# Graph network in one launch: W tiles' slots rotated by two, record loads in two pieces, layer matmuls in seven equal shares

**Profiler page.** How to read it: one execution, slowest core, us unless ns; L and a number is a source line. 1 busy time by engine, 2 the same in 40 slices (tenths; PEclk the granted TensorE clock), 3 DMA queues, 4 the chain that set the end, 5 groups by cost and what they waited for, 6 DMA issues and landing times.

```text
span 915.3 us, 19703 instructions
## 1 busy us (share of the span) xinstructions
PE 827.3 (90%) x5447; PEld 610.7 (67%) x5447; DVE 529.0 (58%) x2141; ACT 473.9 (52%) x1903; POOL 423.9 (46%) x431
## 2 busy tenths in 40 slices
PE   5676599999989989899798969997999999999997
PEld 3235388899879988788787968984444445444444
DVE  7988689999979978878677858953000004000002
ACT  1102699999979978777677858951000102000001
POOL 1677777777777777777777777000000000000000
PEclk9855699999999999988988979998999999999999
DMA  8599756567656666556556654465888886888862
GB/s 318 172 356 352 234 148 196 160 189 208 196 148 195 182 199 171 166 165 167 163 162 183 183 151 149 149 239 202 289 301 305 294 294 216 302 308 288 298 254 71
DMA packets 155613, 199.64 MB, mean 218 GB/s; under 512 B 117918, under 2 KB 122317, under 8 KB 149106
## 3 DMA queue, kind: packets, MB, share of 16 engines
q1 hardware_dynamic: 125864, 138.31, 48.3%
q10 hardware_dynamic: 16330, 45.80, 13.7%
q0 software_dynamic: 13312, 14.48, 5.3%
HBM read 118.83 MB, written 78.68 MB: 216 GB/s over the span
## 4 chain that ended last, share of the span: by engine, by line
PE 39%; POOL 27%; issue 17%; DVE 7%; DMA 6%; SPq 2%; ACT 0%; POOLq 0%; DVEq 0%; ACTq 0%
PE acc L963 30%; POOL records L504 27%; DMA records<-stage 3%; DMA stage<-metaX 2%; PE acc L891 1%; PE acc L852 1%; PE acc L768 1%; PE acc L769 1%; PE acc L834 1%; DVE arena L1101 1%; PE acc L896 1%; DVE arena L1040 1%; DVE z_sb L1358 1%; DMA rec<-records 1%; DVE stats L1118 1%
## 5 line engine op out<-in xcount | busy, mean ns | idle before, releaser
L504 POOL DMA_INDIRECT records<-stage x416 | 419.5, 1008 | 149.8 <-issue 122.3
L891 PE MATMUL acc<-ohw,ohd 128*128 128x128 f32 (+1 forms) x1300 | 278.2, 297 | 0.0
L963 PE MATMUL acc<-arena,ohd 128*128 128x512 f32 (+1 forms) x700 | 270.7, 549 | 5.1 <-issue 5.1
L654 ACT ACTIVATE arena<-acc 128x256 f32<-128x256 f32 (+1 forms) x625 | 239.1, 383 | 54.9 <-PE acc L896 40.1
L1215 DVE TENSOR_SCALAR ohd<-iotaD,rec 128x128 f32<-128x128 f32 x650 | 201.9, 311 | 83.9 <-PE acc L896 40.7
L896 PE MATMUL acc<-rec,ohs 128*128 128x66 f32 x1300 | 229.4, 259 | 0.0
L963 PEld LDWEIGHTS acc<-arena,ohd 128*128 128x128 f32 x700 | 126.0, 191 | 149.8 <-issue 149.6
L891 PEld LDWEIGHTS acc<-ohw,ohd 128*128 128x128 f32 x1300 | 209.7, 201 | 0.0
L896 PEld LDWEIGHTS acc<-rec,ohs 128*128 128x128 f32 x1300 | 207.8, 201 | 0.3
L608 ACT ACTIVATE ohw<-ohs,rec 128x128 f32<-128x128 f32 x450 | 182.6, 406 | 28.8 <-DVE ohs L1216 28.8
L1216 DVE TENSOR_SCALAR ohs<-iotaF,rec 128x128 f32<-128x128 f32 x650 | 194.6, 299 | 0.0
(11 more groups left out here) (179 smaller groups left out, 447.6 us busy)
## 6 DMA issues: line engine op xcount, KB each, us to landing
arena<-wmat SPq DMA_DIRECT2D x50, 1562.5 KB, 7.2
wmat<-arena ACTq DMA_DIRECT2D x72, 390.5 KB
rec<-records SPq DMA_DIRECT2D x24, 884.0 KB, 5.3
records<-rec SPq DMA_DIRECT2D x19, 884.0 KB, 5.9
stage<-in_edge_attr_dram SPq DMA_DIRECT2D x103, 128.0 KB
wmat<-arena ACTq DMA_DIRECT2D x24, 391.0 KB
records<-stage POOLq DMA_INDIRECT x416
records<-rec ACTq DMA_DIRECT2D x6, 884.0 KB, 9.0
```

Of the source, the lines that this page charges most:

```text
L504: pool.indirect_dma_start(out=records[:, :], out_offset=bass.IndirectOffsetOnAxis(ap=stage[0:n, k, c, REC:ROW].bitcast(I32), axis=0), in_= ...
L654: act.activation(rows[:, par, :, at:at + n], work[j % 2][:, 0:2 * P].rearrange("p (m n) -> p m n", m=2)[:, :, 0:n], ACT.Copy)
L891: pe.matmul(b[:, P:P + n], ohd[:, s, :], ohw[:, s, P - n:P], start=True, stop=(j < TC - 1), skip_group_check=True)
L963: mm = pe.matmul(acc[:, lo:hi], hslot[:, k, :], wslot[:, k, lo:hi], start=first, stop=False, skip_group_check=True)
```

**Starting point.**

- time, median of 3: 919.06 us (918.99 to 919.25)
- the profiled execution: 917.35 us, its span 915.3 us
- TensorE (PE) busy: 827.3 us, 90% of the span
- VectorE, ScalarE, GpSimd busy: 529.0, 473.9, 423.9 us
- mean granted TensorE clock: 0.927 of full speed
- DMA: 199.64 MB, mean 218 GB/s
- chain that ended last: PE 39%, POOL 27%, issue 17%, DVE 7%, DMA 6%
- build of the tiles: until about 602 us
- projections of layer 0: about 607 to 622 us
- two convolutions: 627 us to the end

**Reference program.**

```python
h = relu(layernorm(x))                      # 3125 x 128
hl = h @ W_lin + b_lin                      # layer 0
msg = hl[dst] + edge_attr @ W_edge + b_edge # 53125 x 128
x = x + relu(segment_sum(msg, src))

h = relu(layernorm(x))                      # layer 1
w = concat(edge_weight, ones)               # loops added
dinv = rsqrt(segment_sum(w, row))           # 0 where the degree is 0
def gcn_conv(h, W, b):
    return segment_sum((dinv[row] * w * dinv[col])[:, None] * (h @ W)[col], row) + b
x = x + gcn_conv(relu(gcn_conv(h, W1, b1)), W2, b2)
```

**Patch.** Three things. The slot of W tile c moves on by two, so that tiles 0 and 1 of the first convolution go to slots 2 and 3; their loads are issued once the row before the last is summed and stored, ahead of the last row's store; tile 2 goes to slot 0 after the last C row is used, tile 3 to slot 1 after the last W row is stored. Every load of a tile's records is two transfers, columns 0 to 5 and 6 to 25, with a semaphore each, where it was one for tiles 0 to 23 and four for tile 24. The convolutions' matmuls, and the copies of their sums, cover seven shares of 447 columns (the last 443), each at the start of a PSUM bank, where it was six of 512 and one of 53; a projection waits for the share that holds its last column.

```diff
@@ -211,7 +211,7 @@
         stage_in = [sem(f"stage_in{k}") for k in range(NSTG)]
         scattered = [sem(f"scattered{k}") for k in range(NSTG)]
         rec_in = [sem(f"rec_in{k}") for k in range(NREC)]
-        last_in = [sem(f"last_in{k}") for k in range(3)]
+        rec_rest = [sem(f"rec_rest{k}") for k in range(NREC)]
         ohd_ready = sem("ohd_ready")
         ohw_ready = sem("ohw_ready")
         built = sem("built")
@@ -262,7 +262,7 @@
         WEIGHED = range(2, TC, 3)
         BY_ACT = TC - len(WEIGHED)
         STORES = 4
-        LOADS = ((0, 5), (5, 12), (12, 19), (19, TC))
+        LOADS = ((0, 6), (6, TC))
         EDGE_ADDS = (4, 8, 12, 16, 20)
         FROM = 3
         ADD = 1
@@ -284,6 +284,8 @@
             return ap.bitcast(BF16).rearrange("p (n h) -> p n h", h=2)[:, :, 1]
 
         banks = [(b * BANK, min(NP, (b + 1) * BANK)) for b in range(NB)]
+        SHARE = -(-N // NB)
+        shares = [(b * BANK, b * SHARE, min(N, (b + 1) * SHARE) - b * SHARE) for b in range(NB)]
 
         def columns_of(t):
 
@@ -307,7 +309,7 @@
 
         def slot_of(r, c):
 
-            return (c + r * T) % 4
+            return (c + r * T + 2) % 4
 
         def sorted_fits(eng):
 
@@ -405,7 +407,8 @@
                         all_zeroed(sp)
                     sp.wait_ge(rec_free, t + 1)
                     at = records[bass.ds(t * (P * TC), P * TC), :].rearrange("(p j) r -> p j r", p=P)
-                    sp.dma_start(rec[:, m, :, :], at).then_inc(rec_in[m], 16)
+                    for done, (lo, hi) in zip((rec_in[m], rec_rest[m]), LOADS):
+                        sp.dma_start(rec[:, m, lo:hi, :], at[:, lo:hi, :]).then_inc(done, 16)
 
                 def tile_records(t, m):
                     first, end = unit(t), unit(t + 1)
@@ -434,25 +437,38 @@
                         stage_load(UNITS - 1, k, last=(k == NSTG - 1))
                     with sp.If(end == n + 1):
                         load_records(T - 2, (T - 2) % NREC)
-                last = records[(T - 1) * P * TC:T * P * TC, :].rearrange("(p j) r -> p j r", p=P)
-                sp.wait_ge(rec_free, T)
-                for n, (lo, hi) in enumerate(LOADS):
-                    sp.dma_start(rec[:, (T - 1) % NREC, lo:hi, :], last[:, lo:hi, :]).then_inc(
-                        last_in[n - 1] if n else rec_in[(T - 1) % NREC], 16)
-
-
+                load_records(T - 1, (T - 1) % NREC)
+
+                def load_weights(r, q, c):
+                    k = slot_of(r, c)
+                    sp.dma_start(wslot[:, k, 0:N], wmat[bass.ds(q * (4 * P) + c * P, P), :]).then_inc(w_in[k], 16)
+
+                def reload(r):
+                    def load(q, c):
+                        sp.wait_ge(w_used, q * 4 + (c + 1 + r * T))
+                        load_weights(r, q, c)
+                    return load
+
+                sp.wait_ge(row_summed, T + 1)
+                sp.wait_ge(w_out[1], 16 * STORES * (T // 2))
+                sp.wait_ge(w_out[0], 16 * STORES * (T // 2))
+                for c in range(2):
+                    load_weights(0, 0, c)
                 sp.wait_ge(row_ready, T)
                 for n in range(STORES):
                     cols = slice(n * N // STORES, (n + 1) * N // STORES)
                     sp.dma_start(wmat[(T - 1) * P:NP, cols], rows[:, 0, 1, cols]).then_inc(w_out[0], 16)
                 sp.wait_ge(sum_done, 1)
+                load_weights(0, 0, 2)
                 sp.wait_ge(w_out[0], 16 * STORES * (T // 2 + 1))
-                for r in range(2):
-                    def load_weights(q, c):
-                        k = slot_of(r, c)
-                        sp.wait_ge(w_used, q * 4 + (c + 1 + r * T))
-                        sp.dma_start(wslot[:, k, 0:N], wmat[bass.ds(q * (4 * P) + c * P, P), :]).then_inc(w_in[k], 16)
-                    weight_tiles(sp, load_weights)
+                load_weights(0, 0, 3)
+                reload(0)(0, 4)
+                with sp.Fori(1, (T - 5) // 4) as q:
+                    for c in range(1, 5):
+                        reload(0)(q, c)
+                for c in range((T - 5) // 4 * 4 + 1, T):
+                    reload(0)(0, c)
+                weight_tiles(sp, reload(1))
             with sp.Else():
                 all_zeroed(sp)
                 for k in range(NSTG):
@@ -595,6 +611,12 @@
                     hi = min(hi, N)
                     act.activation(dstT[0:n, OFF + lo:OFF + hi], acc[0:n, lo:hi], ACT.Copy).then_inc(sum_copied, 1)
 
+            def copy_shares(r):
+
+                for b, (to, at, n) in enumerate(shares):
+                    act.wait_ge(sum_done, r * NB + b + 1)
+                    act.activation(sumT[:, OFF + at:OFF + at + n], acc[:, to:to + n], ACT.Copy).then_inc(sum_copied, 1)
+
             fast = sorted_fits(act)
             with act.If(fast):
                 act.sem_inc(rec_free, NREC)
@@ -734,7 +756,9 @@
                         return a[:, bass.ds(t, 1), :].rearrange("p a f -> p (a f)")
 
                     weight_tiles(act, scale_rows)
-                copy_sums(2 + r, sumT, P)
+                    copy_shares(2 + r)
+                with act.Else():
+                    copy_sums(2 + r, sumT, P)
 
         @block.tensor
         def _(pe):
@@ -952,15 +976,14 @@
 
                         k, t = slot_of(r - 1, c), q * 4 + c
 
-                        before_ = (r - 1) * len(range(k, T, 4))
+                        before_ = (r - 1) * sum(slot_of(0, a) == k for a in range(T))
                         pe.wait_ge(w_in[k], q * 16 + 16 * (c // 4 + 1 + before_))
                         pe.wait_ge(h_ready, t + (1 + (r - 1) * T))
-                        for b, (lo, hi) in enumerate(banks):
-                            hi = min(hi, N)
+                        for b, (to, at, n) in enumerate(shares):
                             first = isinstance(q, int) and t == 0
                             if first:
                                 pe.wait_ge(rows_done, (r - 1) * NB + b + 1)
-                            mm = pe.matmul(acc[:, lo:hi], hslot[:, k, :], wslot[:, k, lo:hi], start=first,
+                            mm = pe.matmul(acc[:, to:to + n], hslot[:, k, :], wslot[:, k, at:at + n], start=first,
                                            stop=False, skip_group_check=True)
                             if isinstance(q, int) and t == T - 1:
                                 mm.then_inc(sum_done, 1)
@@ -976,7 +999,7 @@
                     pe.wait_ge(z_ready, r + 1)
                     chunk_sums(r + 1)
                 for g in range(NB):
-                    pe.wait_ge(sum_copied, (r + 1) * NB + g + 1)
+                    pe.wait_ge(sum_copied, (r + 1) * NB + min(NB, ((g + 1) * BANK - OFF - 1) // SHARE + 1))
                     project(r, g)
 
         @block.vector
@@ -1205,12 +1228,9 @@
                 def one_hots(q, u):
                     m, j, s = (u // TC) % NREC, u % TC, u % 4
                     r = rec[:, m, j, :]
-                    if isinstance(q, int) and q * NREC + u // TC == T - 1:
-                        for n, (lo, _) in enumerate(LOADS[1:]):
-                            if j == lo:
-                                dve.wait_ge(last_in[n], 16)
-                    elif j == 0:
-                        dve.wait_ge(rec_in[m], q * 16 + (16 + 16 * (u // (NREC * TC))))
+                    if j in (LOADS[0][0], LOADS[1][0]):
+                        part = rec_rest[m] if j else rec_in[m]
+                        dve.wait_ge(part, q * 16 + (16 + 16 * (u // (NREC * TC))))
                     dve.wait_ge(built, q * (NREC * TC) + (u + 1))
                     dve.tensor_scalar(ohd[:, s, :], iotaD[:, :], r[:, DE + 3:DE + 4], None, ALU.is_equal)
                     ins = dve.tensor_scalar(ohs[:, s, :], iotaF[:, :], r[:, DE + 2:DE + 3], None, ALU.is_equal)
```

**Outcome.** Change in run time: -1.0%.

The changed kernel takes 908.9 us, median of 4 runs (906.75 to 910.87), against 919.02 for the kernel before beside it; the ratio is 0.9897, 95% interval 0.9874 to 0.9920. So it is 7 to 12 us faster, where 16 were forecast. Its median lies just under the upper edge of the range of 897 to 909; the ratio taken on the 919.06 us that the forecast started from gives 909.6 us, just above it. The profiled execution took 910.87 us, its span 908.9 us.

The account below looks back on a forecast made before the run. Prediction: GpSimd's scatter queue sets the pace until about 571 us, and in the layers TensorE never waits. Terms of 2.5, 6.5 and 7 us sum to 16 us off 919.06, giving 903 us, range 897 to 909.

Parts of the forecast that it names:

- The shares: Convolution matmuls: fourteen passes of 447 columns take 5.22 to 5.26 us a tile, saving 0.14 us 50 times, 7 us.
- The start: First convolution's first matmul: loading tiles 0 and 1 some 7 us earlier removes 5.0 us idle and 1.5 us slow start, 6.5 us.
- it is the W tile that is missing: Before the first convolution's first matmul: TensorE's 5.05 us idle is a wait for the W tile; earlier loads remove 5.0 us.
- The slow start: First convolution's first seven passes: 4.99 us instead of 3.0 at a lowered clock; most of it goes with the idle time, 1.5 us.
- The records: Last step behind the scatters: with the first 6 of 26 columns landing alone, the first one-hot comes about 2.5 us earlier.
- The rival: GpSimd's scatters: two smaller record transfers per tile slow their pace by 4%, 22 us, giving 925 us; slower had chance 0.02.
- the copies of the sums by shares stay hidden behind the projections: At a layer's end: copying the sums by shares stays hidden behind the projections; no saving or cost was put on it.

Follow-up runs that it names:

- a second comparison: The changed kernel as it is, run once more on one chip with the kernel before: 910.82 against 919.21 us, ratio 0.9904 (0.9879 to 0.9928).

**Why the prediction was right in its direction, wrong in the mechanism of the start and too high in its size.**

The change makes the kernel about 9 us faster (919.02 to 908.9 us, ratio 0.9897; a second comparison 0.9904). The main cause is the equal shares: alone they take the kernel to 912.27 from 917.88 us, ratio 0.9932, because a pass of 53 columns cost 0.11 us instead of its columns' 0.04, and 100 of them lay on a path where TensorE never waits. That leaves 3 to 4 of the 9 to 10 us to the other two parts, the rotated slots with early loads (ratio 0.9984 alone, 0.9969 to 1.0000) and the record loads (1.0006), of which neither is clearly told from zero. The forecast was 16 us in three terms: 7 for the shares, 6.5 for the start of the first convolution, 2.5 for the records. The step that failed is the second one.

**The shares, forecast 7 us: the mechanism was right, the size too high.** They measured 5.4 us in the traces. The term that was off is the saving per W tile, taken as 0.14 us. It is 5.365 - 5.254 = 0.111 us. Half of the slack was on the "before" side: 5.38 us a tile was worked out from the busy time of all 50 tiles with the slow start taken off at a guess; the second convolution, which has no slow start, gives 5.365 directly. The other half was on the "after" side: a tile of 447-column passes was forecast at 5.22 to 5.26 us and the saving taken from the middle, 5.24, where 5.254 was measured. The Trainium skill says, in TensorE: Matmul & The Clock Gate, section "Wait — 56ns, not 53.3ns?", that a warm matmul costs its columns' time and some 2.5 ns more; the trace is near that, with 5.254 us / 14 = 375.3 ns for a 447-column pass where 5/6 ns a column, two cycles at 2.4 GHz, are 372.5. Both kernels put 3125 columns through in 14 passes, so by this rule alone both would take 5.24 us a tile, an estimate from the page's 2.5 ns. The changed kernel's 5.254 agrees with it and the 5.365 of the kernel before doesn't: the rule leaves out what the two 53-column passes cost, 0.11 us each. Three weight loads in 0.41 us show their spacing, and that the load of the weights sets it is argued from that, not tried.

**The start, forecast 6.5 us: the step "it is the W tile that is missing" was wrong.** In the traces the whole change gave 1.3 us here, and a slow start longer by 0.6 us took part of it back, so that 0.7 us were left. Idle time of 5.05 us with no releaser in the profile was given to the most plausible transfer, without looking up when it landed. It had landed at 614.7 us, 12.5 us before. With the first four loads moved ahead or rearranged, the idle time stayed at 3.8 us (4.1 and 4.9 in two more profiles with these loads), and with that change alone the kernel took 917.06 against 917.88 us. What TensorE waited for moved with the W traffic, not with any tile: with the later two loads held back until the projections' end the idle time was 2.42 us, with the same loads let go 4.5 us before the projections' end it was 5.03 us, while the first tile, the scaled features and those rows of layer 0 that the first matmul needs were ready in both. The transfers that moved with it are packets of instructions, at 618 to 620 us in the one and 623 to 625.5 in the other. In all eight profiles, of seven kernels, the first matmul came 1.66 to 1.74 us after the end of one 16 KB packet of instructions, whatever the idle time. So TensorE enters the branch of the first convolution and has to wait until its code has come. That the packet is late because it queues behind W tiles on the same DMA engines fits the two kernels with loads held back, but the profile doesn't show the queue itself; nor does it say for which engine a packet is, and the link to TensorE is this constant distance. The Trainium skill says in Runtime: NRT & Kernel Launch, section "Instruction fetch mechanics", that a taken branch whose target isn't loaded must wait for a DMA of it; the trace agrees, with 2.42 us at quiet queues and 5.0 us at busy ones. Counted from the projections' end, the 16 KB packet ended 2.1 to 3.2 us later with the rotation and its early loads, 3.4 to 3.7 without: about 0.9 us is what they won.

**The slow start, within it 1.5 us: not won.** After 3.8 us idle TensorE still ran at the lower granted clock, 0.50 of full speed (1.2 GHz), from 625.89 to 630.7 us; the first convolution was 2.60 us longer than the second one, against 1.98 us in the kernel before, where the low stretch was 627.20 to 630.7. With 2.42 us idle it was no shorter than that, 621.70 to 625.1 us, and cost 1.91 us. Over all profiles this loss was 1.9 to 3.2 us. It doesn't follow the idle time but the time that the matmuls spent at the lower clock (3.4 to 6.0 us): it is half of that and 0.2 us in each. The prediction took for granted that a shorter idle time shortens the low stretch too, and from 5.05 to 3.79 us idle it grew instead, because the start came earlier and the clock came back at the same time.

**The records, forecast 2.5 us: right in the trace, nothing in the time.** The first piece landed 2.5 to 3.3 us after its issue instead of 5.3 to 6.0. But that issue follows the scatters, and they ended at times that spread over 3 us. Alone the split measured 917.52 against 917.88 us, ratio 1.0006 (0.9985 to 1.0027), which excludes the 2.5 us. What fails is the assumption that the moment of the issue stays where one trace had it. Whether the split itself moves the scatters' end a little is open.

**The rival,** scatters slowed by 4%, didn't come: 1015 ns each instead of 1008, with the same gaps. That the copies of the sums by shares stay hidden behind the projections held: the stretch between the convolutions went from 6.54 to 6.38 us.

**What to carry to other kernels.**

Split a matmul's columns evenly over the banks rather than leave a short rest, since a rest of 53 columns cost as much as 130: it is worth 0.11 us a tile here, times every tile on a path bound by TensorE. Before an idle stretch is put down to a transfer, look up when that transfer landed; if everything that the engine's semaphores wait for is there, look for instruction packets in the DMA queues, and try to keep bulk traffic away from the time when an engine enters a new block (here 2.1 us in the trace, too little for the timed runs to show). A gain behind a queue whose end moves by microseconds from run to run can't be claimed from one trace.

**What the hardware showed that was not expected.**

- Entering a block of code cost TensorE 2.4 us with the DMA queues quiet and up to 5.4 us with 400 GB/s of other traffic, though the projections before it had kept it busy for 15 us. At the entry to the second convolution, with 110 to 170 GB/s of traffic around the packet, it cost nothing: its first matmul followed the projections directly. There the 16 KB packet of instructions had ended 3.0 to 3.4 us ahead of it, where at the first one the matmul came 1.66 to 1.74 us after the packet's end.
- The releaser that the changed kernel's profile named for that wait, VectorE's last rows, was refuted by a run in which TensorE started before them.
- After 2.4 to 5.4 us of idle time the granted clock fell to its lower level, and the matmuls ran at it for 3.4 to 6.0 us (3.5 before the change, 4.8 after, 3.4 with two loads held back until the projections' end).
- Runs of the kernel before spread from 914.1 to 923.1 us, about 1%; the last record load on the path was issued at times 3.3 us apart over eight profiles.
